# The same calls in another sequence on every engine of a decoder layer

**Profile.** One profiled execution on the slowest core, in us unless ns is written; L12 is line 12 of the kernel. 1 busy time (PEld: TensorE's weight loads), 2 busy tenths in 40 slices (PEclk: granted clock), 3 DMA queues, 4 the chain that ended last, 5 costly groups with the idle time before them and its releaser, 6 DMA issues. The chain is left out here.

```text
span 435.9 us, 7122 instructions
## 1 busy us (share of the span) xinstructions
PE 415.6 (95%) x2601; PEld 356.2 (82%) x2601; DVE 265.3 (61%) x660; ACT 243.1 (56%) x402; POOL 178.1 (41%) x161
## 2 busy tenths in 40 slices
PE   2989999899999999899999999999999999999996
PEld 1856578678788788788898898898898998989996
DVE  4868779978699977967766548332424432443324
ACT  3787984699468994779456345232334323333321
POOL 1222634154704624231921743443253346426353
PEclk9999999999999999999999999999999999999999
DMA  7705030102100220010110200010020012104102
GB/s 263 271 2 169 0 125 23 48 26 72 45 7 2 72 74 2 0 26 1 29 45 2 74 0 2 21 47 5 2 73 2 2 49 71 27 2 133 61 0 74
DMA packets 11666, 21.20 MB, mean 49 GB/s; under 512 B 1264, under 2 KB 6128, under 8 KB 11632
## 3 DMA queue, kind: packets, MB, share of 16 engines
q1 hardware_dynamic: 11344, 20.75, 14.6%
q10 hardware_dynamic: 288, 0.01, 0.0%
HBM read 18.65 MB, written 2.10 MB: 48 GB/s over the span
## 5 line engine op out<-in xcount | busy, mean ns | idle before, releaser
L1130 PE MATMUL bank<-x3t_parts,w_hi 128*128 128x512 f32 (+1 forms) x640 | 167.4, 351 | 0.0
L435 POOL TENSOR_TENSOR h_lo<-h_raw,h_hi 128x512 fp32r<-128x512 f32 x64 | 82.8, 1301 | 158.9 <-ACT h_hi L765 158.8
L1130 PEld LDWEIGHTS bank<-x3t_parts,w_hi 128*128 128x128 f32 x640 | 110.4, 189 | 15.3 <-issue 1.3
L1130 PE MATMUL bank<-x3t_parts,w_lo 128*128 128x512 f32 (+1 forms) x320 | 111.3, 348 | 0.0
L1800 DVE TENSOR_TENSOR h_raw<-bank,h_raw 128x512 f32<-128x512 f32 x64 | 44.0, 688 | 91.0 <-ACT h_raw L761 74.3
L761 ACT ACTIVATE h_raw<-bank 128x512 f32<-128x512 f32 x64 | 37.9, 598 | 80.6 <-PE bank L1130 80.5
L1130 PE MATMUL bank<-w_hi,h_hi 128*128 128x256 f32 x256 | 73.9, 289 | 1.4 <-POOL h_lo L435 1.0
L1130 PE MATMUL bank<-w_hi,h_lo 128*128 128x256 f32 x256 | 72.3, 282 | 0.0
L1130 PE MATMUL bank<-w_lo,h_hi 128*128 128x256 f32 x256 | 71.9, 281 | 0.0
L1811 DVE SCALAR_TENSOR_TENSOR x_all<-bank,combine,x_all 128x256 f32<-128x256 f32 x128 | 55.5, 478 | 22.7 <-PE bank L1130 22.4
L1130 PEld LDWEIGHTS bank<-x3t_parts,w_lo 128*128 128x128 f32 x320 | 60.6, 189 | 7.8
(11 more groups left out here) (145 smaller groups left out, 607.8 us busy)
## 6 DMA issues: line engine op xcount, KB each, us to landing
w_raw<-w_experts SPq DMA_DIRECT2D x14, 512.0 KB, 3.6
w_raw<-w_experts SPq DMA_DIRECT2D x14, 256.0 KB, 2.9
out<-x_all SPq DMA_DIRECT2D x8, 256.0 KB, 3.3
x_all<-x SPq DMA_DIRECT2D x1, 1792.0 KB, 11.3
ctx_in<-ctx_t SPq DMA_DIRECT2D x3, 512.0 KB, 5.0
h_raw<-ctx_t SPq DMA_DIRECT2D x2, 512.0 KB, 6.3
ctx_in<-ctx_t SPq DMA_DIRECT2D x3, 256.0 KB, 3.1
w_raw<-w_xy SPq DMA_DIRECT2D x2, 256.0 KB, 4.3
```

The lines of the kernel that those rows point to most:

```text
L435: pool.tensor_tensor(hidden(h_lo, n, f), hidden(h_raw, n, f), hidden(h_hi, n, f).bitcast(F32), ALU.subtract).then_inc(hlo_done.sem, 1)
L1130: last = pe.matmul(dst, p(k), q(k), start=(n == 0), stop=(n == 3 * C - 1))
```

**Timings so far.**

| | us |
|---|---|
| time, median of 3 | 437.96 |
| profiled execution, its own time | 437.69 |
| its span | 435.9 |
| TensorE matmul busy (2601 instructions) | 415.6 (95%) |
| TensorE weight load busy (overlaps) | 356.2 (82%) |
| VectorE busy (660) | 265.3 (61%) |
| ScalarE busy (402) | 243.1 (56%) |
| GpSimd busy (161) | 178.1 (41%) |

**Task.**

```python
x = x + attn(layernorm(x))    # xy = x W_xy; a causal convolution of 4 taps; two block-diagonal gates;
                              # a linear scan over time; gelu(y) * h, times W_resid
x = x + xattn(layernorm(x))   # softmax(q [k_cache, k_new] / 16) [v_cache, v_new], times wo
x = x + ffn(layernorm(x))     # sum over 8 experts of weights_e * (silu(x Wg_e) * (x Wu_e)) Wd_e
```

**Patch.** The diff has some 1,000 lines, and all of it moves calls within an engine's list; no call is added, dropped or given other arguments or buffers. TensorE's own list changes only up to expert step 15, and the lists of the sync queue, GpSimd, ScalarE and VectorE change nearly to their ends. Its core:

```diff
 # GpSimd
             rest_of_h(32, 0)
+            expert_lo(11, 2)
+            for c in range(2):
+                expert_lo(12, c)
             for c in range(2):
                 rest_of_h(33, c)
-            for c in range(2):
-                expert_lo(12, c)
+            rest_of_h(34, 0)
             expert_lo(12, 2)
-            for c in range(2):
-                rest_of_h(34, c)
+            rest_of_h(34, 1)
...
 # ScalarE
             silu(32, 0)
             round_h(32, 0)
-            for c in range(2):
-                silu(33, c)
-            for c in range(2):
-                round_h(33, c)
             expert_hi(12, 0)
+            silu(33, 0)
+            round_h(33, 0)
+            silu(33, 1)
+            expert_hi(12, 1)
+            round_h(33, 1)
...
             expert_hi(13, 0)
             silu(37, 0)
+            expert_hi(13, 1)
             round_h(37, 0)
-            expert_hi(13, 1)
...
 # TensorE
             v_new(0, 0)
-            y(1, 0)
+            k_context(2, 0)
             probs_transpose(0)
             attend(0)
-            for c in range(2):
-                k_context(2, c)
+            k_context(2, 1)
+            y(1, 0)
             k_context(3, 0)
+            y(1, 1)
             t3(0)
...
             half_of_gate_up(7, 1)
             for c in range(2):
+                k_new(3, c)
+            for c in range(2):
                 xr(4, c)
-            for c in range(2):
-                k_new(3, c)
...
 # VectorE
             normalize(0, 0)
+            rest_of_w_xy(0)
+            for c in range(2):
+                rest_of_t1(0, c)
             decay_argument()
-            for c in range(2):
-                rest_of_t1(0, c)
-            for c in range(2):
-                rest_of_w_xy(c)
-            decay_series()
+            rest_of_w_xy(1)
             for c in range(2):
                 conv(0, 0, c)
             conv(0, 0, 2)
             conv(0, 0, 3)
-            conv(0, 1, 0)
-            decay_rates()
-            conv(0, 1, 1)
+            for c in range(2):
+                conv(0, 1, c)
             conv(0, 1, 2)
             conv(0, 1, 3)
+            decay_series()
+            decay_rates()
             ln_statistics(0, 1)
-            normalize(0, 1)
...
             scan(0, 1)
             gelu_times(0, 1)
+            normalize(0, 1)
             rest_of_fold(1)
```

More of the change, by code:

```diff
@@ L365, in _ @@
                 load_expert(4, c)
-            for c in range(2):
-                load_expert(5, c)
+            load_expert(5, 0)
             load_context(6)
             load_context(7)
+            load_expert(5, 1)
             for c in range(2):
@@ L463, in _ @@
                 rest_of_x3(0, c)
+            expert_lo(2, 0)
             rest_of_h(0, 0)
+            expert_lo(2, 1)
             inverse_deviation(1, 1)
             for c in range(2):
-                expert_lo(2, c)
+                input_gate(2, c)
             rest_of_h(1, 0)
+            rest_of_h(2, 0)
+            inverse_deviation(0, 3)
             expert_lo(2, 2)
-            inverse_deviation(0, 3)
-            for c in range(2):
-                input_gate(2, c)
-            rest_of_h(2, 0)
             for c in range(2):
@@ L489, in _ @@
             rest_of_h(5, 0)
+            inverse_deviation(0, 4)
             expert_lo(4, 2)
@@ L508, in _ @@
             input_gate(4, 1)
+            expert_lo(6, 1)
             inverse_deviation(2, 3)
             rest_of_h(8, 0)
+            rest_of_h(9, 0)
+            inverse_deviation(1, 4)
             for c in range(2):
                 round_x3(3, c)
+            rest_of_h(9, 1)
             for c in range(2):
                 rest_of_x3(3, c)
[L515 to L518, removed]
+            rest_of_h(10, 0)
             expert_lo(6, 2)
-            for c in range(2):
-                rest_of_h(10, c)
+            rest_of_h(10, 1)
             rest_of_h(11, 0)
             for c in range(2):
+                expert_lo(7, c)
+            expert_lo(7, 2)
+            for c in range(2):
                 rest_of_h(12, c)
[L525 to L529, removed]
             inverse_deviation(2, 4)
@@ L535, in _ @@
             for c in range(2):
+                rest_of_h(13, c)
+            for c in range(2):
                 rest_of_h(14, c)
             rest_of_h(15, 0)
+            rest_of_h(16, 0)
+            rest_of_h(17, 0)
             expert_lo(8, 0)
-            rest_of_h(16, 0)
-            for c in range(2):
-                rest_of_h(17, c)
+            rest_of_h(17, 1)
             rest_of_h(18, 0)
             expert_lo(8, 1)
+            expert_lo(8, 2)
             rest_of_h(18, 1)
@@ L560, in _ @@
                 rest_of_h(25, c)
+            expert_lo(10, 0)
             for c in range(2):
                 rest_of_h(26, c)
-            rest_of_h(27, 0)
-            expert_lo(10, 0)
-            rest_of_h(27, 1)
+            for c in range(2):
+                rest_of_h(27, c)
             expert_lo(10, 1)
+            expert_lo(10, 2)
             rest_of_h(28, 0)
             for c in range(2):
+                expert_lo(11, c)
+            for c in range(2):
                 rest_of_h(29, c)
-            expert_lo(10, 2)
-            for c in range(2):
-                expert_lo(11, c)
-            expert_lo(11, 2)
             for c in range(2):
@@ L813, in _ @@
                 take_t2(0, c)
-            for c in range(2):
[L815 to L819, removed]
+            expert_hi(1, 0)
+            sigmoid(1, 0, 0)
+            take_knew(0, 0)
+            sigmoid(1, 0, 1)
+            take_knew(0, 1)
+            expert_hi(1, 1)
             for c in range(2):
@@ L828, in _ @@
                 tanh_of(1, c)
+            take_vctx(1, 1)
+            square(1, 0)
+            take_kctx(2, 0)
+            square(1, 1)
             for c in range(2):
[L830 to L833, removed]
+                root(1, c)
             take_kctx(2, 1)
+            take_kctx(3, 0)
             for c in range(2):
                 take_t3(0, c)
-            root(1, 1)
             gelu(1, 0)
+            take_kctx(3, 1)
+            take_kctx(4, 0)
             take_logits(0)
-            for c in range(2):
-                take_kctx(3, c)
+            take_kctx(4, 1)
+            gelu(1, 1)
             route_tanh(0)
-            for c in range(2):
-                take_kctx(4, c)
-            gelu(1, 1)
             route_exponentials(0)
             silu(0, 0)
+            expert_hi(2, 0)
             round_h(0, 0)
+            silu(1, 0)
             for c in range(2):
                 take_t1(2, c)
-            silu(1, 0)
-            expert_hi(2, 0)
             take_xr(2, 0)
+            round_t2(1, 0)
+            take_xr(2, 1)
+            round_t2(1, 1)
             for c in range(2):
[L855 to L858, removed]
+                take_t2(1, c)
+            expert_hi(2, 1)
             silu(2, 0)
+            sigmoid(2, 0, 0)
             round_h(1, 0)
+            round_h(2, 0)
+            sigmoid(2, 0, 1)
             for c in range(2):
[L862 to L866, removed]
+                take_knew(1, c)
             for c in range(2):
@@ L874, in _ @@
             tanh_of(2, 1)
-            square(2, 0)
+            for c in range(2):
+                square(2, c)
             take_tp(1)
             take_vnew(1, 1)
-            square(2, 1)
             for c in range(2):
                 expert_hi(3, c)
[L881 to L884, removed]
+            root(2, 0)
+            take_vctx(2, 0)
+            root(2, 1)
+            take_vctx(2, 1)
             for c in range(2):
@@ L890, in _ @@
             round_h(3, 0)
+            for c in range(2):
+                expert_hi(4, c)
             take_logits(1)
-            expert_hi(4, 0)
             for c in range(2):
                 take_t1(3, c)
-            silu(4, 0)
             route_tanh(1)
             take_xr(3, 0)
+            silu(4, 0)
+            take_xr(3, 1)
             for c in range(2):
                 round_t2(2, c)
+            round_h(4, 0)
             for c in range(2):
                 take_t2(2, c)
-            take_xr(3, 1)
             route_exponentials(1)
-            expert_hi(4, 1)
-            expert_hi(5, 0)
+            silu(4, 1)
+            silu(5, 0)
             for c in range(2):
                 take_knew(2, c)
[L908 to L911, removed]
+            expert_hi(5, 0)
+            round_h(4, 1)
             exponentials(2)
@@ L933, in _ @@
             silu(6, 0)
+            expert_hi(5, 1)
             for c in range(2):
@@ L939, in _ @@
             take_logits(2)
+            silu(7, 0)
             route_tanh(2)
-            take_t1(4, 0)
+            for c in range(2):
+                take_t1(4, c)
             route_exponentials(2)
-            take_t1(4, 1)
+            round_h(7, 0)
             for c in range(2):
@@ L947, in _ @@
                 take_t2(3, c)
```

(251 more changed lines are left out.)

28 lines of the change are left out of this document (10 added, 18 removed).

**Forecast.** The prediction took TensorE's matmuls to bound the kernel, busy 415.59 of 436 us. Its terms, -0.4 - 0.2 - 1.6 + 0.5 = -1.7 us, gave 436.3 us, with a range of 433.8 to 438.2.

**After the run.** Change in run time: -1.1%.

| | before | after |
|---|---|---|
| time, median, us | 437.9 (5 runs, 437.77 to 438.03) | 433.12 (5 runs, 432.82 to 433.62) |
| ratio, 95% interval | | 0.9894 [0.9883, 0.9904] |
| profiled execution, us | 437.69 | 433.11 |
| its span, us | 435.9 | 431.4 |
| TensorE matmul busy, us | 415.6 | 413.6 |

The kernel is 4.8 us faster, 1.1%. TensorE's idle time fell by 2.5 us, from 20.3 to 17.8 us (span less busy), and its busy time by 2.0 us with the same 2601 matmuls. VectorE's busy time fell by 5.8 us, although it runs the same instructions.

What follows compares the result with a forecast made beforehand.

Steps and rivals of the forecast that it cites:

- TensorE is the bound, and only its gaps can be won: Whole kernel: matmuls busy 415.59 of 436 us; the change can win no more than the gaps and a little of the start.
- A fifth to a quarter of the middle gaps comes back: Between the first 11 and last 16 us: of the rest of 8.01 us idle on TensorE, 1.6 us is won.
- k_context and k_new ahead of y and xr fill gaps: Middle of the kernel: TensorE gets k_context or k_new work ahead of y and xr; part of the 1.6 us gain.
- 0.6 us at the start: Start: 0.4 us from making an input weight ahead of the transposed input's rest, 0.2 us from first gates starting sooner.
- 0.5 us lost behind 220 us: Behind 220 us: TensorE's order is unchanged without a gap to give, so other engines can only lose; 0.5 us taken.
- The strongest way to a slower end: Stage without a gap: two or three ScalarE weight roundings or GpSimd parts delay matmuls awaiting h_lo; time about 439.3 us.

**Why the prediction was wrong.**

The direction was right and the size was not: 436.3 us was predicted, 1.7 us of gain, with a range down to 433.8 us; measured are 433.12 us, 4.8 us of gain. The main cause of the measured gain is that VectorE's queue no longer runs late between 72 and 85 us. There four normalisation instructions (xn) took 3.38 us in the old kernel because GpSimd made two weight parts beside them, and 1.39 us in the new one, where GpSimd makes the parts earlier; and 1.9 us of layer-norm statistics were moved from that stretch to a place where VectorE had been idle. With GpSimd's two parts cut to 16 columns, and no order changed, the old kernel took 435.47 us in place of 437.9 us; with the statistics moved alone it took 436.02 us. With GpSimd's parts and the statistics both back in their old places the new kernel took 436.12 us: 3.0 of the 4.8 us are lost again.

- *TensorE is the bound, and only its gaps can be won.* This held in kind: the large gains lie where TensorE had stalled. But the gaps as the windows show them were too small a measure. The ends of matmuls in the profile are modelled, and a part of a stall lies in what it shows as busy time: at 66 to 87 us the idle time shown was 1.53 us, and with it gone TensorE's calls gained 2.23 us between 75 and 85 us. Over the whole kernel busy time fell by 2.0 us beside 2.5 us of idle time; some 0.7 us of the 2.0 us is no such stall but the pace of the first gates' matmuls (1.83 us against 1.10 us), told at the end.
- *A fifth to a quarter of the middle gaps comes back, since each has another releaser: 1.6 us.* This is the step that failed. Call by call, TensorE's lead over the old kernel grew by 3.46 us from 17 to 262 us, net of 1.23 us lost. The releasers had different names but not different causes: the waits for xn, the convolution (xc) and the rest of the transposed input (x2t_lo) around 80 us were one late VectorE queue, and with it relieved all three went. Why VectorE was late could be read before: two equal convolution instructions of 0.55 and 1.49 us, and xn at 596 ns on average beside a shortest one of 391 ns, both in the old trace. The prediction took durations as fixed and counted only waits.
- *k_context and k_new ahead of y and xr fill gaps.* Half right. k_new(3) ahead of xr(4) lets xr(4) cover the copy of the keys that the scores wait for: with that pair put back alone the new kernel took 434.37 us, 1.25 us more. At 47 to 62 us, where k_context goes ahead of y, the new kernel lost 0.37 us of lead instead; that this order is the reason was not tested.
- *0.6 us at the start: 0.4 us from the rest of the weights, 0.2 us from the earlier convolution.* Both came and were larger. The new kernel leads by 0.52 us at the first xr matmul and by 1.07 us at 17 us, as the convolution, freed of the decay series, lets the second gates start sooner. But 0.86 us of it are lost at 31 us. There a third GpSimd weight part, moved ahead of GpSimd's inverse deviation, holds VectorE's tiny var_eps, which that deviation needs, for 1.30 us in place of 0.17 us. With that part put back alone the new kernel took 432.56 us, 0.56 us less.
- *0.5 us lost behind 220 us, where TensorE's order is unchanged and has no gap to give.* This did not come. From 190 us on the lead grew by a further 0.58 us. TensorE's order is in fact changed up to expert step 15, which ends near 266 us.
- *The strongest way to a slower end: weight roundings on ScalarE between a silu and its round_h, 439.3 us.* They held up no matmul: the window from 305 to 349 us has no idle time before or after. The 439.3 us do not follow from the rows given either: two or three roundings of 840 ns are 1.7 to 2.5 us, which makes 438.0 to 438.8 us of the forecast 436.3 us.

The rest is read from the two traces alone. At 108 to 112 us TensorE's t3(1) goes ahead of half of an expert step, and the router's wait for ScalarE's copy shrinks from 0.80 to 0.28 us. Of the 1.68 us at 172 to 190 us, about 1.1 us is a wait for h_lo, the rest of the hidden values, at 184 us that is gone. In the old kernel VectorE's combine, 0.19 us long in the new one, lasted 0.99 us, to 182.34 us, beside a GpSimd instruction that ended at 182.30 us, and the h_raw behind it came late by as much. The two rows of the kernel before, then the one of the kernel after:

```profile
181.03 1.27 POOL L435 TENSOR_TENSOR h_lo<-h_raw,h_hi 128x512 fp32r<-128x512 f32 x1 [12.38 <-ACT h_hi L765]
181.35 0.99 DVE L1793 TENSOR_TENSOR combine<-golden,gsum 128x32 f32<-128x32 f32 x1
...
179.15 0.19 DVE L1793 TENSOR_TENSOR combine<-golden,gsum 128x32 f32<-128x32 f32 x1
```

That this late h_raw made the whole wait is argued, not shown.

**What to carry to other kernels.**

Before calling an order good, look for equal instructions of unequal length: sort one VectorE group by duration and see what GpSimd did beside the long ones. A table with one duration for each instruction cannot price such a pair, so an order found under it may bring a collision in as easily as out (here one of each was priced: taken out of the old kernel it gave 2.4 us, taken out of the new one 0.6 us). And waits with different names that lie within some 10 us of each other may all hang on one late queue: count them once as a cause, and add their sizes as the gain.

**What the runs showed that was not expected.**

- Even the smallest instruction can be held for long. var_eps on two values for each partition took 1.30 us beside GpSimd's 3.73 us of weight parts, and 0.17 us without. In the old trace one of the 15 var_eps took over 0.2 us, in the new one seven (0.28 to 1.30 us); only the one at 31 us was taken out alone, so more may be left to win.
- The faster pace of TensorE's first matmuls can come earlier at no gain. In the old kernel with GpSimd's two weight parts shortened, whose start is unchanged, the first gates' four matmuls took 1.10 us, as in the new kernel; in the old kernel's own trace 1.83 us. But the second gates then waited 0.63 us for xc, and started no sooner than in the old kernel. The granted clock reads 1.00 in all three traces at 11 to 22 us, so it does not tell the reason for the two paces. This difference explains nothing of the lead at 17 us; the earlier xr matmul and the earlier convolution do.
